# Moving the absolute sums of a ternary layer's weights into the mamba layer before it, and making the ternary values with ScalarE's sign

## The diff under test

- In phase A, SyncE's queue now also loads the 64 float32 pieces, into three buffers `ws` that lie over tiles used only in the scan (`X2`, `eb`, `CE`): eight pieces at the end of tiles 0 to 2 (beside weight units 42 to 49), eight at the start of tiles 1 to 3 (before units 2, 4, ... 16), and sixteen at the end of tile 3.
- ScalarE sums each piece with an absolute-value activation that accumulates; in a convolution stage one piece after every second chunk.
- Phase B starts with the sums. Its single pass over the pieces has six buffers. ScalarE makes sign(w + threshold), eight pieces ahead of the GELU of tile 0, and VectorE takes the minimum of "w greater than threshold" and that sign. GpSimd has only the casts.
- Phase D takes the semaphores of the weight ring over from phase B (not shown below).

```diff
--- before.py
+++ after.py
@@ -95,9 +95,6 @@
     hb = P.sb("hb", [128, 16 * TILE], BF16)
     sg = [P.sb(f"sg{i}", [128, TILE], BF16) for i in range(NG)]
     Xd = [P.sb(f"Xd{i}", [128, 16 * 192], BF16) for i in range(2)]
-    X2 = P.sb("X2", [128, DI], BF16)
-    eb = [P.sb(f"eb{i}", [128, TILE], F32) for i in range(2)]
-    CE = [P.sb(f"CE{i}", [128, TILE], BF16) for i in range(4)]
     Rh = P.sb("Rh", [72, NH * 128], BF16)
     Lst = P.sb("Lst", [72, TILE], BF16)
     state = P.sb("state", [128, 1024], F32)
@@ -125,6 +122,15 @@
     negA = P.sb("negA", [NH, 1], F32)
     epsr = P.sb("epsr", [128, 1], F32)
 
+
+    U = Scope(nc, main, "pAw_")
+    X2 = U.sb("X2", [128, DI], BF16)
+    eb = [U.sb(f"eb{i}", [128, TILE], F32) for i in range(2)]
+    CE = [U.sb(f"CE{i}", [128, TILE], BF16) for i in range(4)]
+    U.close()
+    V = Scope(nc, main, "pAy_")
+    ws = [V.sb(f"ws{i}", [128, 1024], F32) for i in range(3)]
+
     U = Scope(nc, main, "pAu_")
     Ef = [U.sb(f"Ef{i}", [128, TILE], F32) for i in range(4)]
     Mb = [U.sb(f"Mb{i}", [128, TILE], BF16) for i in range(4)]
@@ -152,9 +158,18 @@
     S = P.sems("d_ini d_late d_x0 d_x0b d_x1 d_x2 d_x3 d_c0 d_c1 d_c2 d_c3 d_c4 d_c5 d_w0 d_w1 d_w2 d_w3 d_w4 d_w5 d_w6 d_w7 "
                "d_L v_sel v_ini a_eA v_eA a_xq p_st a_ln v_ln v_xn g_res "
                "p_pj a_pj a_cx v_cv a_cv a_dt v_dt p_ms v_ms a_bt p_gt a_gt p_hT v_X v_X2 p_sU v_st a_sb g_dec "
-               "p_E a_E v_M p_y a_y g_CE v_yg p_w p_o v_o")
+               "d_s0 d_s1 d_s2 a_ws p_E a_E v_M p_y a_y g_CE v_yg p_w p_o v_o")
 
     G["ring"] = [S["d_w%d" % k] for k in range(NS)], 16 * NU * ntiles // NS
+
+    def load_piece(e, i, k):
+
+        if k % 16 == 0 or k == 48:
+            e.wait_ge(S["p_y"], 32 * (i + 1))
+            e.wait_ge(S["p_sU"], 4 * (i + 1))
+        if k >= 3:
+            e.wait_ge(S["a_ws"], k - 2)
+        e.dma_start(ws[k % 3][:], G["B_piece"](k)).then_inc(S["d_s%d" % (k % 3)], 16)
 
     def x_tile(i, c):
         return xr[:, c * T + i * TILE:c * T + (i + 1) * TILE]
@@ -210,6 +225,11 @@
                 if u == 24 and i + 1 < ntiles:
                     e.dma_start(xv[:, :, (i + 1) * TILE:(i + 2) * TILE],
                                 xi[:, :, (i + 1) * TILE:(i + 2) * TILE]).then_inc(S["d_x%d" % (i + 1)], 16)
+                if i > 0 and u in range(2, 18, 2):
+                    load_piece(e, i - 1, 16 * (i - 1) + 8 + (u - 2) // 2)
+                if u >= 42:
+                    for k in ([16 * i + u - 42] if i + 1 < ntiles else [48 + 2 * (u - 42), 49 + 2 * (u - 42)]):
+                        load_piece(e, i, k)
                 if n >= NS:
                     e.wait_ge(*unit_used(n - NS))
                 e.dma_start(ring[n % NS][:], wt[u]).then_inc(S["d_w%d" % (n % NS)], 16)
@@ -240,6 +260,11 @@
         e.wait_ge(S["a_ln"], b + 5)
         e.activation(var[:], var[:], AF.Exp, scale=-0.5).then_inc(S["a_ln"], 1)
 
+    def sum_piece(e, k):
+        e.wait_ge(S["d_s%d" % (k % 3)], 16 * (k // 3 + 1))
+        e.activation(ws[k % 3][:], ws[k % 3][:], AF.Abs,
+                     accum_out=G["acc"][:, k:k + 1]).then_inc(S["a_ws"], 1)
+
     def conv_silu(e, i, c):
         n = 16 * i + c
         e.wait_ge(S["v_cv"], 5 * n + 4)
@@ -258,6 +283,8 @@
     def exp_L(e, i, p):
 
         n = 16 * i + p
+        if p == 0 and i > 0:
+            e.wait_ge(S["a_ws"], 16 * i)
         e.wait_ge(S["p_E"], 48 * i + nth_eL(p) + 1)
         if n >= 2:
             e.wait_ge(S["g_CE"], n - 1)
@@ -340,6 +367,8 @@
                     e.activation(R3[:], R3[:], AF.Exp).then_inc(S["a_dt"], 1)
                 if c >= 1:
                     conv_silu(e, i, c - 1)
+                if i > 0 and c % 2 == 1:
+                    sum_piece(e, 16 * (i - 1) + 8 + c // 2)
             conv_silu(e, i, 15)
             e.wait_ge(S["p_ms"], 2 * i + 1)
             if i > 0:
@@ -370,6 +399,8 @@
                 gate_silu(e, i, j)
             if i + 1 < ntiles:
                 norm_scales(e, i + 1)
+            for k in range(16 * i, 16 * i + (8 if i + 1 < ntiles else 16)):
+                sum_piece(e, k)
 
 
     def norm_dve(e, i):
@@ -466,6 +497,8 @@
         n = 4 * i + q
         if hh == 0 and n >= 1:
             e.wait_ge(S["p_sU"], n)
+        if n > 0 and q == 0 and hh == 0:
+            e.wait_ge(S["a_ws"], 16 * i)
         ed = msb[:, 128 + q * 32 + 16 * hh:128 + q * 32 + 16 * hh + 16].rearrange("p (j f) -> p j f", f=2)
         e.tensor_tensor(X2[:, 1024 * hh:1024 * hh + 1024].rearrange("p (j f c) -> p j f c", j=8, f=2), hT(q, hh),
                         bcast(ed, [128, 8, 2, 64], 3), ALU.mult).then_inc(S["v_X2"], 1)
@@ -586,6 +619,8 @@
                     e.tensor_tensor(sv, sv, bcast(msb[:, 256 + 16 * q:272 + 16 * q], [128, 16, 64], 2),
                                     ALU.mult).then_inc(S["g_dec"], 1)
                 e.wait_ge(S["a_E"], 48 * i + nth_eL(pc) + 1)
+                if pc == 0 and i > 0:
+                    e.wait_ge(S["a_ws"], 16 * i)
                 if m >= 4:
                     e.wait_ge(S["p_y"], 2 * m - 6)
                 e.tensor_tensor(CE[m % 4][:].rearrange("p (j t) -> p j t", j=4),
@@ -770,8 +805,9 @@
                                       hb[:, j * TILE:(j + 1) * TILE], start=(j == 0), stop=(j == 15))
                     op.then_inc(S["p_w" if half == 0 else "p_o"], 1)
 
+    V.close()
     P.close()
-    return dict(sp=sp, act=act, dve=dve, pool=pool, pe=pe, end=[(S["v_o"], 8 * ntiles)])
+    return dict(sp=sp, act=act, dve=dve, pool=pool, pe=pe, end=[(S["v_o"], 8 * ntiles), (S["a_ws"], 64)])
 
 
 
...
@@ -862,13 +898,10 @@
     xn = [P.sb(f"xn{i}", [128, KC * TILE], BF16) for i in range(2)]
     hb = P.sb("hb", [128, NFC * TILE], BF16)
     ring = [P.sb(f"ring{i}", [128, 2048], BF16) for i in range(NS)]
-    ws = [P.sb(f"ws{i}", [128, 1024], F32) for i in range(4)]
-    wlt = [P.sb(f"wlt{i}", [128, 1024], BF16) for i in range(3)]
-    wltd = P.sb("wltd", [128, 1024], BF16)
-    acc = P.sb("acc", [128, 64], F32)
+    ws = [P.sb(f"ws{i}", [128, 1024], F32) for i in range(NW)]
+    wsg = [P.sb(f"wsg{i}", [128, 1024], BF16) for i in range(3)]
     tot = P.sb("tot", [128, 2], F32)
     thr = P.sb("thr", [128, 2], F32)
-    nthr = P.sb("nthr", [128, 2], F32)
     onesf = P.sb("onesf", [128, 128], F32)
     sb1 = P.sb("sb1", [128, NFC], F32)
     sb2 = P.sb("sb2", [128, KC], F32)
@@ -876,14 +909,13 @@
     pkm = [P.ps(f"pkm{i}", [128, 512], F32) for i in range(6)]
     L["stat"] = [P.ps(f"stat{i}", [128, 512], F32) for i in range(2)]
 
-    S = P.sems("d_ini d_s0 d_s1 d_s2 d_s3 d_t0 d_t1 d_t2 d_t3 d_t4 d_t5 d_t6 d_t7 "
-               "v_ini v_rd v_sc p_sc g_lt v_lt v_tn a_xq p_st a_m2 v_var a_rs v_xn p_h a_h p_w p_o v_o")
+    S = P.sems("d_ini d_s0 d_s1 d_s2 d_s3 d_s4 d_s5 d_t0 d_t1 d_t2 d_t3 d_t4 d_t5 d_t6 d_t7 "
+               "v_ini v_sc p_sc a_sg v_tn a_xq p_st a_m2 v_var a_rs v_xn p_h a_h p_w p_o v_o")
 
 
     d_w, w0 = G["ring"]
 
-    def piece(m):
-        return W[m // 2][:, (m % 2) * 1024:(m % 2 + 1) * 1024]
+    piece = G["B_piece"]
 
     def unit_used(n):
 
@@ -904,9 +936,12 @@
         e.wait_ge(S["v_tn"], 2 * n + 2)
         e.dma_start(wt[n], ring[n % NS][:]).then_inc(S["d_t%d" % (n % NS)], 16)
 
-    def by_pool(m):
-
-        return m % 4 != 3
+    def signs(e, m):
+
+        e.wait_ge(S["d_s%d" % (m % NW)], 16 * (m // NW + 1))
+        if m >= 3:
+            e.wait_ge(S["v_tn"], m - 2)
+        e.activation(wsg[m % 3][:], ws[m % NW][:], AF.Sign, bias=thr[:, m // 32:m // 32 + 1]).then_inc(S["a_sg"], 1)
 
     def bank_free(e, n):
 
@@ -923,19 +958,13 @@
         e.dma_start(sb1[:], b1T).then_inc(S["d_ini"], 16)
         e.dma_start(sb2[:], b2T).then_inc(S["d_ini"], 16)
         for m in range(64):
-            if m >= 4:
-                e.wait_ge(S["v_rd"], m - 3)
-            e.dma_start(ws[m % 4][:], piece(m)).then_inc(S["d_s%d" % (m % 4)], 16)
-        for m in range(64):
-            if m < 4:
-                e.wait_ge(S["v_rd"], 61 + m)
-            else:
-                e.wait_ge(S["v_tn"], m - 3)
-            e.dma_start(ws[m % 4][:], piece(m)).then_inc(S["d_s%d" % (m % 4)], 16)
-            if m >= 5 and m % 2 == 1:
-                store_unit(e, (m - 5) // 2)
-        store_unit(e, 30)
-        store_unit(e, 31)
+            if m >= NW:
+                e.wait_ge(S["v_tn"], m - NW + 1)
+            e.dma_start(ws[m % NW][:], piece(m)).then_inc(S["d_s%d" % (m % NW)], 16)
+            if m >= 7 and m % 2 == 1:
+                store_unit(e, (m - 7) // 2)
+        for n in range(29, 32):
+            store_unit(e, n)
         for n in range(32, 32 * ntiles):
             load_unit(e, n)
 
@@ -946,32 +975,28 @@
             norm_cast(e, S, 0, j, xr, L)
         norm_act(e, S, 0, L)
         e.wait_ge(S["d_ini"], 32)
+        e.wait_ge(S["v_sc"], 3)
+        for m in range(8):
+            signs(e, m)
         for i in range(ntiles):
             for fc in range(NFC):
+                if i == 0:
```

(67 more changed lines are left out.)

## The program it belongs to

```python
def _ternary(w):                       # W1 [4096, 1024], W2 [1024, 4096], float32
    scale = jnp.maximum(jnp.mean(jnp.abs(w)), 1e-08)
    return jnp.clip(jnp.round(w / scale), -1.0, 1.0)

x = x + mamba(_layernorm(x))           # phase A
h = _layernorm(x) @ _ternary(W1).T + b1
h = gelu(h)
x = x + h @ _ternary(W2).T + b2        # phase B
x = x + linear_attention(_layernorm(x))  # phase C
x = x + dequant_ffn(_layernorm(x))     # phase D
```

## Baseline

| | before |
|---|---|
| time, median of 3 runs | 2533.69 us (2532.94 to 2536.31) |
| the profiled execution's own time | 2542.24 us |
| its span on the slowest core (core 6) | 2540.6 us |
| spans of the 8 cores | 2513.2 to 2540.6 us |
| busy share: PE, DVE, ACT, POOL | 78%, 43%, 33%, 15% |
| phase A, sum pass, threshold, ternary pass with tile 0 (core 6) | to 862, to 988, to 1004, to 1231 us |
| ACT on 128x512, L356 and L955 (mean) | 597 and 687 ns |
| VectorE's sum of one piece, L987 (mean) | 1220 ns |
| VectorE's ternary step, L1015 (mean of 48) | 1745 ns |

### Profiler output for the unedited kernel

One profiled execution on the slowest core, in us unless ns is written; L12 is line 12 of the kernel. 1 busy time (PEld: TensorE's weight loads), 2 busy tenths in 40 slices (PEclk: granted clock), 3 DMA queues, 4 the chain that ended last, 5 costly groups with the idle time before them and its releaser, 6 DMA issues.

```text
span 2540.6 us, 29802 instructions; the slowest of 8 cores (2513.2 to 2540.6 us)
## 1 busy us (share of the span) xinstructions
PE 1987.2 (78%) x9354; PEld 885.9 (35%) x9354; DVE 1098.4 (43%) x1555; ACT 845.7 (33%) x1379; POOL 381.8 (15%) x249
## 2 busy tenths in 40 slices
PE   3458968977968600774899998688888699999999
PEld 1123334434424200231344443233333244444444
DVE  6625675565575366556220201444555423131311
ACT  3426456466465100310314031343434331303110
POOL 5012412412412001676000000000000000000000
PEclk8768987977988855887999999799999799999999
DMA  9970430430420596998857673466400144545454
GB/s 141 133 138 25 130 88 17 134 92 9 134 67 18 163 284 189 259 256 232 185 174 160 193 188 114 112 116 91 92 1 1 42 150 149 182 150 181 151 177 147
DMA packets 105606, 334.38 MB, mean 132 GB/s; under 512 B 12680, under 2 KB 12976, under 8 KB 102320
## 3 DMA queue, kind: packets, MB, share of 16 engines
q1 hardware_dynamic: 96096, 289.80, 37.1%
q0 software_dynamic: 8736, 42.61, 12.8%
q10 hardware_dynamic: 624, 0.06, 0.0%
HBM read 349.61 MB, written 67.63 MB: 164 GB/s over the span
## 4 chain that ended last, share of the span: by engine, by line
PE 55%; DVE 13%; DMA 12%; issue 7%; ACT 7%; POOL 3%; another core or an unknown queue 1%; SPq 1%; DVEq 0%; ACTq 0%; POOLq 0%
PE pD_pkm L1601 13%; DMA pB_ws<-B_W 7%; PE pB_pkm L1065 7%; PE pD_pkm L1615 7%; PE pB_pkm L1050 6%; PE pAp_bank L606 4%; PE pC_bank L1413 3%; DVE pA_cvt L445 3%; PE pC_bank L1435 2%; PE pAp_bank L769 2%; PE pC_bank L1465 2%; POOL pB_wlt L973 2%; DMA A_wt_scr<-A_W 2%; PE pAp_bank L618 1%
## 5 line engine op out<-in xcount | busy, mean ns | idle before, releaser
L606 PE MATMUL pAp_bank<-pA_xn,pA_ring 128*128 128x512 bf16 x1088 | 273.9, 410 | 102.7 <-DMA pA_ring<-A_wt_scr 59.7
L1601 PE MATMUL pD_pkm<-pD_xn,pD_wu 128*128 128x512 bf16 x1536 | 334.2, 381 | 14.6 <-DVE pD_xn L838 14.6
L1065 PE MATMUL pB_pkm<-pB_hb,pB_ring 128*128 128x512 bf16 x1024 | 235.5, 394 | 56.8 <-DVE xr L1025 35.4
L1050 PE MATMUL pB_pkm<-pB_xn,pB_ring 128*128 128x512 bf16 x1024 | 236.3, 394 | 45.7 <-DVE pB_ring L1015 45.7
L1601 PEld LDWEIGHTS pD_pkm<-pD_xn,pD_wu 128*128 128x128 bf16 x1536 | 150.7, 98 | 198.0 <-issue 18.2
L606 PEld LDWEIGHTS pAp_bank<-pA_xn,pA_ring 128*128 128x128 bf16 x1088 | 109.6, 103 | 258.6 <-issue 155.7
L1577 DVE TENSOR_TENSOR pD_hb<-pD_gs,pD_pkm 128x512 bf16<-128x512 bf16 x96 | 66.0, 687 | 268.8 <-PE pD_pkm L1601 258.9
L973 POOL TENSOR_SCALAR pB_wlt<-pB_ws,pB_nthr 128x1024 bf16<-128x1024 f32 x48 | 138.1, 2891 | 253.0 <-DVE pB_thr L996 198.1
L1065 PEld LDWEIGHTS pB_pkm<-pB_hb,pB_ring 128*128 128x128 bf16 x1024 | 102.6, 101 | 189.2 <-issue 77.7
L1615 PE MATMUL pD_pkm<-pD_hb,pD_wd 128*128 128x512 bf16 x768 | 166.4, 379 | 0.0
L1050 PEld LDWEIGHTS pB_pkm<-pB_xn,pB_ring 128*128 128x128 bf16 x1024 | 102.7, 101 | 178.5 <-issue 67.8
(11 more groups left out here) (194 smaller groups left out, 2705.2 us busy)
## 6 DMA issues: line engine op xcount, KB each, us to landing
pB_ws<-B_W SPq DMA_DIRECT2D x128, 512.0 KB, 6.3
pA_ring<-A_wt_scr SPq DMA_DIRECT2D x200, 256.0 KB, 2.7
pB_ring<-B_wt_scr SPq DMA_DIRECT2D x96, 512.0 KB, 4.1
pD_wu<-D_wgu_scr SPq DMA_DIRECT2D x96, 512.0 KB, 4.1
pD_wd<-D_wd_scr SPq DMA_DIRECT2D x32, 768.0 KB, 5.2
B_wt_scr<-pB_ring SPq DMA_DIRECT2D x32, 512.0 KB, 7.5
D_wgu_scr<-D_wgu POOLq DMA_DIRECT2D x4, 3072.0 KB, 27.1
C_W_scr<-C_W POOLq DMA_DIRECT2D x5, 2048.0 KB, 24.3
```

The costliest lines, as they stand in the source:

```text
L606: op = e.matmul(dst[:, 0:TILE], ring[n % NS][:, k * 128:(k + 1) * 128], xn[:, k * TILE:(k + 1) * TILE], start=(k == 0), stop=(k == KC - 1))
L1050: op = e.matmul(pkm[(40 * i + fc) % 6][:, 0:TILE], ring[n % NS][:, (fc % 2) * 1024 + k * 128:(fc % 2) * 1024 + (k + 1) * 128], xn[i % 2][: ...
L1065: op = e.matmul(pkm[(40 * i + 32 + dm) % 6][:, 0:TILE], ring[n % NS][:, f * 128:(f + 1) * 128], hb[:, fc * TILE:(fc + 1) * TILE], start=(f ...
L1601: op = e.matmul(bank(m)[:, 0:TILE], wu[n % NU][:, half * 1024 + k * 128:half * 1024 + (k + 1) * 128], xn[i % 2][:, k * TILE:(k + 1) * TILE ...
```

## Expected

The prediction took DMA, not an engine, to bound the stretch between the mamba layer and the ternary layer's matmuls. Terms -126 + 10 + 15 + 3 - 2 = -100 us gave 2435 us, range 2405 to 2472.

## On the chip

New time over old: 0.9556, so faster.

The changed kernel takes 2423.18 us (median of 4 runs, 2415.71 to 2425.61) against 2534.07 us before; the ratio is 0.9556 (95% interval 0.9533 to 0.9580), 112 us less. In some executions of a kernel the cores of one die show a lower granted clock and the time is some per cent longer; all ratios here leave these out. The profiled execution took 2415.71 us, its slowest core (core 4) 2414.2 us.

A forecast was written before the change was run, and what follows sets the result against it.

The forecast's parts named there:

- The reading leaves the stretch: Between mamba layer and ternary layer's matmuls: of 142 us, 126 us of reading go, 16 us of norm and threshold stay.
- the exposed casts: Norm's first half, 16 ScalarE casts once hidden under the sums, is now exposed: +10 us.
- What phase A pays: Scan layer: sixteen pieces at the last tile's end make it end about 15 us later; convolution stages are allowed 3 us.
- The ternary pass: From threshold to tile 1: six buffers gain about 20 us, the attention weights' first cast costs 16 us; net given as -2.
- The loss: In the ternary pass: first attention-weight cast, no longer behind GpSimd's comparisons, falls inside it; 2.1 MB, 16 us.
- The gain: In the ternary pass, without GpSimd's 2.85 us link: six buffers fill the DMA share's missing 0.11, about 20 us.
- the missing 0.11 of the DMA share: Ternary pass moves 256 GB/s at DMA share 0.89; six buffers can fill the rest, about 20 us.
- The way to the other side: Scan layer: weight loads queue behind pieces, all 126 us return, buffers win nothing against the cast: 2560 us; chance of slower 0.02.

## Review

### Why the prediction was right

The forecast was 2435 us, 100 us less than before, with a range of 2405 to 2472; the kernel took 2423 us, 112 us less than before.

**The main cause.** Phase B could not make its first weight before all 64 float32 pieces had been read and summed, and for that time TensorE had almost nothing to do (6.4 us of work in 100 us, DMA share 0.94). The change reads and sums them in phase A, where DMA and ScalarE had room. With the sums moved back into phase B and all else as changed, the kernel took 2514 us, 92 us more. The other 20 us are the faster ternary pass.

**The reading leaves the stretch (forecast -126, and +10 for the exposed casts).** Right: from the end of phase A to the threshold the time fell from 138.3 to 26.7 us, -111.6 against -116. What is left is what the forecast left there, 16 us of norm and threshold and 10 us of casts; the 4 us between -116 and -111.6 come from the time before, 142 us on the slowest core and 138.3 in the median of the eight. The norm's first half had been hidden under the sums; after the change the chain shows its 15 casts with 7.91 us.

**What phase A pays (forecast +18: 15 at its end, 3 in the convolution stages).** Right in place, and near in size. The tail (from the last scan matmul to the end of phase A) grew by 15.8 us and each of three convolution stages by 1.8 us, 5.4 where 3 were allowed: 21.2 us together. With the reading and the sums left out the kernel took 21.5 us less. The sixteen pieces at the end are interleaved on one in-order queue with the last eight weight units, and that queue waits for ScalarE to free one of three buffers. TensorE's output projection, 27.6 us before, is drawn out to 45 us on the slowest core (43 in the median); in these 45 us the queue waited 27.0 us for ScalarE, in 13 waits, and ScalarE in its turn for the landings. These lines of the changed kernel show the queue in that tail (start us, us until the last issue, what), where issues of two pieces are spread over up to 5.9 us by those waits, and each weight unit comes behind them:

```profile
833.42 5.91 SPq L172 DMA_DIRECT2D pAy_ws<-B_W  x2
839.42 0.39 SPq L235 DMA_DIRECT2D pA_ring<-A_wt_scr  x1
840.89 3.80 SPq L172 DMA_DIRECT2D pAy_ws<-B_W  x2
844.78 0.49 SPq L235 DMA_DIRECT2D pA_ring<-A_wt_scr  x1
```

**The ternary pass (forecast -2: about 20 gained, 16 lost to the cast, which by themselves make -4).** This term was mis-sized; it is -22.7 to the first GELU of tile 1, and -21.1 from the first to the last piece. The loss was about right: with the first cast held back the pass shrank by 18.4 us, so that is what the cast costs there. The gain was put at 20 us and is 39.5 us (187.8 to 148.3 us, both without a cast). The step that failed: six buffers were to fill the missing 0.11 of the DMA share and no more, as if 256 / 0.89 = 288 GB/s were the ceiling, and the shorter link had no price of its own. The same mix of loads and stores reached 312 to 316 GB/s on the slowest cores at a share of 0.98 to 0.99. A DMA share below 1 told that there was room, not how much. The Trainium skill ("HBM Reference", "Specifications (TRN2)") gives about 358 GB/s per core when both cores of a pair stream. With the cast held back the eight cores moved 307 to 328 GB/s over 135 us of the pass, and one of them 354 over its best 60 us. By this figure of the Trainium skill the pass would take 134 us (an estimate, 187.8 x 256 / 358) and the gain would be 54 us, too much where the forecast's 20 were too little.

**What the three terms make.** Measured -111.6, +21.2 and -22.7 us add up to -113, and -112 was measured. The errors partly cancelled: the ternary pass gained 21 us more than forecast, while the stretch between the layers gave 4 us less and phase A cost 3 us more. That the forecast came within 12 us is in part luck.

**Where the 39.5 us come from.** Two parts of the change share them, the two more buffers and the sign on ScalarE, and neither can claim them alone. In the old pass four buffers went round in some 12 us, of which 7 us were a landing and 5 us GpSimd's comparison and VectorE's step. One turn in its chain of waits (start us, us, what), 11.9 us from load to load, is 3.0 us a piece:

```profile
1107.76 6.62 DMA pB_ws<-B_W
1114.59 2.86 POOL pB_wlt L973
1117.68 1.94 DVE pB_ring L1015
1119.68 7.28 DMA pB_ws<-B_W
```

Six buffers with the old engines made the pass 27 us shorter, and ScalarE's short link (1.15 and 1.28 us) with the old four buffers 26 us; the second of the two steps added only 12.6 to 13.1 us to the first. The DMA shares of 0.98 and 0.95 that either step reached alone fit DMA engines that were then nearly full. Part of what two more buffers bring is lost in longer landings: with the short link and no cast in the pass a landing took a median of 7.4 us with four buffers and 11.4 us with six. TensorE did not set the time of the pass: it was busy in 107 of 135 us where the DMA share was 0.98.

**The way to the other side, that weight loads stuck behind the pieces give the whole 126 us back inside phase A,** did not come about; the mechanism is real, but it costs 15.8 us and only where sixteen pieces meet a 27.6 us projection. Where eight pieces stand at the end of a tile, the time from its last scan matmul to the next tile's convolution stage stayed within a microsecond: 56.0, 57.4 and 56.8 us before, 56.8, 56.4 and 56.7 us after.

**Why phase A ended only 13.5 us later.** It paid 21.2 us, but the scans of its first three tiles were 7.0 us shorter in the profile after (119.4, 79.7 and 79.5 us against 122.2, 81.4 and 82.0). No run ties this to the change: the length of a scan goes with the granted clock of TensorE, and kernels with the same code there show either. The second tile's scan took 81.4 us at a mean granted clock of 0.745 before, and 78.6 us at 0.80 with the sums put back in phase B; the third took 82.0 and 82.1 us at 0.73 in both. So phase A ended at 860.6 us in one profile and at 855.5 in another of kernels whose phase A is the same. Why the clock differs stays open, and a single term read from one pair of profiles is no surer than these few microseconds; the ratios have their own intervals.

### What to carry to other kernels

A pass that only prepares a constant for later (a sum or a maximum of weights) can go into an earlier stage whose limit is another resource; here 126 us of reading came to cost 21 us. When a step is taken off an engine, look at what that engine does next: freed of its comparisons, GpSimd issued its 2 MB cast into the one stretch that was bound by DMA, and gave 18 of 39 us back; one wait would have kept them. For a ring of load buffers, divide one whole turn (landing, each engine's step, waits) by the number of buffers and compare it with the time a piece takes when the DMA engines are full. Here the turn gave 3.0 us a piece before, and 148.3 us for 64 pieces, the first six of them loaded ahead, is 2.3 at a share of 0.98. As long as there is such a gap, a shorter link and more buffers both close it (26 and 27 us here), and the second of them brings less (13 us).

### What the runs showed of the hardware that was not expected

- A small cast in DRAM (2.1 MB written) lengthened one landing of a 512 KB piece to 32.3 us, where its neighbours take 11 to 13, with the DMA engines 0.96 busy but moving 194 GB/s instead of 316; with the cast held back no landing on the slowest core took more than 14.2 us. The same DMA queue of casts took 13.9% of 16 engines' span after the change and 12.8% of a longer span before, for the same 42.61 MB.
- ScalarE's sign stood between GELU activations without a table load: the pass of tile 0 has one load ahead of its 32 GELUs and none for 64 signs, and the table loads in all of the kernel are 48, as before. The Trainium skill ("ScalarE: Activation LUTs", "Table sets: the hidden batching unit") says that cheap functions such as absolute value are in every set; for the absolute value the trace agrees, and for the sign, which it does not name there, the trace shows the same. The accumulating form costs a second instruction of 187 ns beside its 1054 ns:

```profile
L265 ACT ACTIVATE pAy_ws<-pAy_ws x64: 1039/1054/1058, 264.7 to 874.0; 128x1024 f32<-128x1024 f32 x64
L265 ACT ACTIVATION_READ_ACCUMULATOR pAy_ws<-pAy_ws x64: 185/187/198, 265.6 to 875.0; 128x1 f32 x64
```

- VectorE's ternary step on operands of the same shapes took a median of 1937 ns beside GpSimd's comparisons and 1284 ns beside ScalarE's signs. On the slowest core of the kernel before it took 1283 to 1286 ns in the 33 cases in which it started while GpSimd stood idle, and 1710 to 2076 ns in the 31 in which a comparison was running.
